# Attention scores as float32 products over 32 rows, in bursts of four row groups, in place of stacked bfloat16 parts

### Which function is being tuned?

```python
h = tok(x)                                    # three-level Haar transform, gates, inverse; 256x256 per image
xn = layernorm(h)                             # b = 32 images, t = 256 tokens, e = 256
k = (xn @ Wk).reshape(b, t, 16, 16).transpose(0, 2, 1, 3)     # 16 heads of 16 numbers
q = (xn @ Wq).reshape(b, t, 16, 16).transpose(0, 2, 1, 3)
v = k                                         # the values are the keys
dot = einsum('bhqd,bhkd->bhqk', q * e**-0.25, k * e**-0.25)
out = einsum('bhqk,bhkd->bhqd', softmax(dot), v)
h = h + out.transpose(0, 2, 1, 3).reshape(b, t, e) @ Wo + bo
n = layernorm(h) * ln_gamma + ln_beta
gamma = max(abs(n)); w_q = clip(round(weight / (mean(abs(weight)) + 1e-5)), -1, 1)
h = h + clip(n * 128 / gamma, ...) @ w_q * (gamma * mean(abs(weight)) / 128)
```

### Which lines change?

Queries and keys stay in SBUF as float32. The keys lie there three times: as projected (`kp`), and in two copies with the even or the odd heads kept (`kx`); in the copies the 16 rows of the other head of a pair hold ones. The queries lie there twice (`qx`), with one head kept and zeros in the other's rows, into which the negated maxima are then written by DMA. A product of 32 rows gives one head's scores. The parts, the DRAM scratch and the stacks go. TensorE works in bursts for two heads: first the four products of token block 0, each in its own group of 32 rows, then the four of block 1. The maxima run 12 heads ahead of the scores, where they ran a whole image ahead (16 heads). The values' transposes and the order of heads follow. The scaling of group 1's coefficients, the tokens of group 1 and the norms of images 2 and 3 come later in the order. The diff, cut to its core:

```diff
-STACK_LOADS = 8
+LEAD = 12
...
-        res = sb("res", [P, EC, 2, T])
-        parts = sb("parts", [P, 2, EC, 2 * PARTS, T], BF16)
-        qs = [sb(f"qs{b}", [P, H, T], BF16) for b in range(2)]
-        ks = [sb(f"ks{b}", [P, H, T], BF16) for b in range(2)]
         parity = sb("parity", [P, 2])
-        kx = sb("kx", [P, EC, T])
-        qx = sb("qx", [P, EC, 2, T])
+        kp = sb("kp", [P, NI, EC, T])
+        kx = sb("kx", [P, NI, EC, 2, T])
+        qx = sb("qx", [P, NI, EC, 2, T])
...
+        ps_m = [pb(f"ps_m{b}") for b in range(2)]
         ps_o = pb("ps_o")
-        ps_a, ps_b = pb("ps_a"), pb("ps_b")
-        ps_y = ps_m + [ps_b]
+        ps_a, ps_b, ps_c = pb("ps_a"), pb("ps_b"), pb("ps_c")
+        ps_y = [ps_c] + ps_m + [ps_b]
...
+                self.xT, self.kT, self.qT = {0: ({14: 2}, {15: 2}, {}), 1: ({3: 3}, {11: 3}, {1: 2, 8: 3})}.get(s, ({}, {}, {}))
+                self.plain_at, self.keys_at, self.queries_at = {1: ({0: 2, 13: 3}, {1: 2, 14: 3}, {2: 2, 10: 3})
+                                                                }.get(s, ({}, {}, {}))
+                self.keys = {7: s + 1} if s + 1 < NI else {}
...
+        def halves_done(i, f):
+            return f + 1 if i == 0 else i + 2
+
+        def place(n):
+            half, parity_of, group = n % H // HC, n % HC // 4, n % 4
+            return n // H, half, parity_of, slice(2 * D * group, 2 * D * (group + 1))
+
+        def pieced(g):
+            return (g // 2 ^ 1) * 2 + g % 2
+
+        def piece_bank(g):
+            return [ps_m[0], ps_m[1], ps_c, ps_s[0]][g % 4] if g < LEAD else ps_m[g % 2]
+
+        def score_bank(n):
+            return (ps_s + ps_m)[n % 4] if n >= H * (NI - 1) + 4 else ps_s[n % 2]
...
         def max_rows(eng, i, half):

-            eng.wait_ge(mlo_ok, 2 * i + half + 1)
-            for part in range(2):
-                eng.dma_start(qs[i % 2][KS + part:KS + part + 1, half * HC:(half + 1) * HC],
-                              mT[:, i % 2, half, part]).then_inc(mrow_in[i % 2], 16)
+            eng.wait_ge(mT_ok, 2 * i + half + 1)
+            for odd in range(2):
+                eng.dma_start(qx[D * (1 - odd):P:2 * D, i, half, odd], mT[4 * odd:4 * odd + 4, i % 2, half]
+                              ).then_inc(mrow_in[i % 2], 16)
...
-        def load(eng, to, i, f, first, size):
-
-            src = parts_dram[i, f, 0]
-            part, head = P * T, HC * T
-            eng.dma_start(to[:, f * HC:(f + 1) * HC].rearrange("p h t -> p (h t)"),
-                          bass.AP(tensor=src.tensor, offset=src.offset + first * part,
-                                  ap=[[head, size * D], [1, head]])).then_inc(stack_in[i % 2][f], 16)
...
+            def max_row(i, half, ps):
                 act.wait_ge(mT_ps, 2 * i + half + 1)
                 if i >= 2:
                     act.wait_ge(mrow_in[i % 2], 64 * (i // 2 - 1) + 32 * (half + 1))
-                copy(mT[:, i % 2, half, 0], ps_b[0:HC, 0:T]).then_inc(mhi_ok, 1)
...
+                copy(mT[:, i % 2, half], ps[0:HC, 0:T]).then_inc(mT_ok, 1)
+
+            def queries(i, f, ps):
+                act.wait_ge(q_ps, halves_done(i, f))
+                here = slice(f, f + 1) if i == 0 else slice(0, EC)
+                size = here.stop - here.start
+                for odd in range(2):
+                    last = copy(qx[:, i, here, odd], ps[:, 0:size * T].rearrange("p (f t) -> p f t", f=size),
+                                parity[:, odd:odd + 1])
+                last.then_inc(qx_ok, 1)
+
+            def keys(i, f, ps):
+                act.wait_ge(kp_ok, halves_done(i, f))
+                here = slice(f, f + 1) if i == 0 else slice(0, EC)
+                size = here.stop - here.start
+                for odd in range(2):
+                    last = act.activation(kx[:, i, here, odd], ps[:, 0:size * T].rearrange("p (f t) -> p f t", f=size),
+                                          ACT.Identity, bias=parity[:, 1 - odd:2 - odd], scale=parity[:, odd:odd + 1])
+                last.then_inc(kx_ok, 1)
...
+            def plain(i, f, ps):
+                dve.wait_ge(k_ps, halves_done(i, f))
+                here = slice(f, f + 1) if i == 0 else slice(0, EC)
+                size = here.stop - here.start
+                dve.tensor_copy(kp[:, i, here], ps[:, 0:size * T].rearrange("p (f t) -> p f t", f=size)
+                                ).then_inc(kp_ok, 1)
...
                 dve.wait_ge(x_in[1], 16)
                 link(forward(dve, seq, 1, 0))
+                link(forward(dve, seq, 1, 1))
                 variance1(0)
                 variance1(1)
                 normalised1(0)
                 normalised1(1)
-                link(forward(dve, seq, 1, 1))
                 link(forward(dve, seq, 1, 2))
                 dve.wait_ge(gprod, 1)
-                rest(0, 0, ps_a)
-                early(0, ps_a)
                 for n in (9, 6, 7, 8, 3, 4, 5):
                     gate_product(1, n)
-                rest(0, 1, ps_b)
-                early(1, ps_b)
+                plain(0, 0, ps_a)
                 gate_product(1, 0)
+                for g in range(4):
+                    piece(g)
                 gate_product(1, 1)
-                rest(1, 0, ps_s[0])
+                plain(0, 1, ps_a)
+                for g in range(4, 8):
+                    piece(g)
+                plain(1, 0, ps_a)
                 gate_product(1, 2, last=True)
-                early_piece(0)
-                early_piece(1)
+                for g in range(8, LEAD):
+                    piece(g)
                 gate_logits(1)
...
+            def piece(g):
+
+                n = pieced(g)
+                i, half, _, _ = place(n)
+                dve.wait_ge(msc_ps, g + 1)
+                if i >= 2 and n % HC in (2, 3) and g % 2 == 0:
                     dve.wait_ge(mT_ps, 2 * (i - 2) + half + 1)
-                scores = ps_m[(H * i + n) % 3][:].rearrange("p (j t) -> p j t", j=2)
-                dve.tensor_reduce(negm[:, i % 2, half, c, 2 * j:2 * j + 2], scores, AX.X, ALU.max, negate=True
+                scores = piece_bank(g)[:].rearrange("p (c t) -> p c t", c=QC)
+                dve.tensor_reduce(negm[:, i % 2, half, :, n % HC], scores, AX.X, ALU.max, negate=True
...
             def slot(t):
                 for h in range(H):
-                    if t.has(1):
-                        piece(t.img(1), h)
+                    if H * t.s + h + LEAD < H * NI:
+                        piece(H * t.s + h + LEAD)
...
             def project(i, f, side, ps):

-                w = w_first if i == 0 else w_attn
+                here = slice(0, T) if i == 0 else slice(f * T, (f + 1) * T)
                 for e in range(EC):
-                    last = pe.matmul(ps[:, side * T:(side + 1) * T], w[:, 1 - side, e, f * P:(f + 1) * P],
-                                     xnT[:, i % 2, e], start=(e == 0), stop=(e == EC - 1))
-                if side == 1:
-                    last.then_inc(qk_ps, 1)
+                    last = pe.matmul(ps[:, here], w_attn[:, 1 - side, e, f * P:(f + 1) * P], xnT[:, i % 2, e],
+                                     start=(e == 0), stop=(e == EC - 1))
+                if i == 0 or f == EC - 1:
+                    last.then_inc((k_ps, q_ps)[side], 1)
...
+                        last = pe.transpose(ps_a[:, (c * EC + f) * P:(c * EC + f + 1) * P],
+                                            kp[:, i, f, c * P:(c + 1) * P], ident[:])
+                last.then_inc(v_ps, 1)
...
+            def piece_free(g):
+
+                i, half, _, _ = place(pieced(g))
+                pe.wait_ge(kp_ok, halves_done(i, half))
+                pe.wait_ge(qx_ok, halves_done(i, half))
+                if 4 <= g < LEAD:
+                    pe.wait_ge(max_ok, g - 3)
+                elif g >= LEAD:
+                    pe.wait_ge(max_ok, g - 1)
+
+            def piece(g, c):
+
+                i, half, odd, rows = place(pieced(g))
+                done = pe.matmul(piece_bank(g)[:, c * T:(c + 1) * T], qx[rows, i, half, odd, c * P:(c + 1) * P],
+                                 kp[rows, i, half], start=True, stop=True)
+                if c == QC - 1:
+                    done.then_inc(msc_ps, 1)
+
+            def score_free(n):
+
+                i, half, _, _ = place(n)
                 if n % HC == 0:
-                    pe.wait_ge(stack_in[i % 2][n // HC], 16 * STACK_LOADS * (i // 2 + 1))
...
+                    pe.wait_ge(kx_ok, halves_done(i, half))
+                    pe.wait_ge(mrow_in[i % 2], 64 * (i // 2) + 32 * (half + 1))
+                if score_bank(n) is score_bank(n - 2) and n >= 2:
+                    pe.wait_ge(exp_ok, n - 1)
+                elif n >= H * (NI - 1) + 8:
+                    pe.wait_ge(exp_ok, n - 3)
+                elif n >= H * (NI - 1) + 4:
+                    pe.wait_ge(exp_ok, H * (NI - 1) + n % 2 + 3)
+
+            def score(n, c):
+
+                i, half, odd, rows = place(n)
```

(171 more changed lines are left out.)

330 lines of the change are left out of this document (74 added, 256 removed).

### What did one profiled run look like?

One profiled execution on the slowest core, in us unless ns is written; L12 is line 12 of the kernel. 1 busy time (PEld: TensorE's weight loads), 2 busy tenths in 40 slices (PEclk: granted clock), 3 DMA queues, 4 the chain that ended last, 5 costly groups with the idle time before them and its releaser, 6 DMA issues.

```text
span 159.6 us, 2635 instructions; the slowest of 8 cores (158.7 to 159.6 us)
## 1 busy us (share of the span) xinstructions
PE 126.8 (79%) x892; PEld 88.5 (55%) x892; DVE 110.6 (69%) x300; ACT 70.2 (44%) x152; POOL 37.8 (24%) x53
## 2 busy tenths in 40 slices
PE   0001898797598999599999688999989889899891
PEld 0001686684475476366775366565656557567780
DVE  2696996689994464937468658958997433358893
ACT  3000500164363013245768675737676767633170
POOL 6000002234259930220252500000224025011100
PEclk9999999999655555559999999999999999999999
DMA  4989314013747986000345675405100000000007
GB/s 149 280 272 340 116 26 105 0 50 105 203 142 203 234 199 184 0 6 2 101 136 164 167 184 134 118 2 147 52 4 2 0 4 4 0 0 4 2 0 263
DMA packets 13570, 16.39 MB, mean 103 GB/s; under 512 B 2164, under 2 KB 10484, under 8 KB 13428
## 3 DMA queue, kind: packets, MB, share of 16 engines
q1 hardware_dynamic: 12916, 15.93, 35.5%
q10 hardware_dynamic: 640, 0.29, 0.8%
HBM read 10.87 MB, written 4.19 MB: 94 GB/s over the span
## 4 chain that ended last, share of the span: by engine, by line
PE 48%; DVE 24%; issue 10%; DMA 7%; POOL 3%; SPq 2%; ACT 2%; ACTq 0%; DVEq 0%; POOLq 0%
PE ps_m L1095 9%; PE ps_o L1124 8%; PE ps_s L1109 6%; DVE prob L716 6%; PE ps_b L1054 4%; PE ps_m L1081 3%; PE ps_m L1253 3%; DMA img<-x 3%; DVE negm L891 3%; PE ps_a L1063 3%; DMA h<-img 3%; SPq L323 2%; PE ps_a L1039 2%; DMA ks<-parts_scratch 2%; DVE negm L776 2%
## 5 line engine op out<-in xcount | busy, mean ns | idle before, releaser
L643 ACT ACTIVATE prob<-ps_s 128x512 f32<-128x512 f32 x64 | 37.2, 600 | 26.1 <-PE ps_s L1109 25.7
L891 DVE TENSOR_REDUCE negm<-ps_m 128x2 f32<-128x512 f32 x48 | 31.4, 683 | 14.3 <-PE ps_m L1081 14.3
L1109 PE MATMUL ps_s<-qs,ks 98*128 98x256 bf16 x128 | 25.2, 285 | 1.1 <-ACT prob L643 0.9
L1081 PE MATMUL ps_m<-ks,qs 96*128 96x256 bf16 x96 | 19.6, 288 | 1.7 <-DMA ks<-parts_scratch 1.7
L1124 PE MATMUL ps_o<-prob,vaug 128*32 128x256 f32 x256 | 17.1, 385 | 0.0
L1109 PEld LDWEIGHTS ps_s<-qs,ks 98*128 98x128 bf16 x128 | 11.3, 101 | 10.3 <-ACT prob L643 5.2
L1095 PE MATMUL ps_m<-kx,qx 32*128 32x256 f32 x64 | 15.8, 619 | 1.2 <-DVE negm L776 1.2
L474 POOL TENSOR_TENSOR parts<-res,parts 128x512 bf16<-128x512 f32 x8 | 10.0, 1250 | 26.6 <-ACT parts L535 26.6
L776 DVE TENSOR_REDUCE negm<-ps_m 128x2 f32<-128x512 f32 x16 | 10.3, 684 | 8.0 <-PE ps_m L1095 8.0
L1142 PE MATMUL ps_o<-gpart,blk 128*128 128x10 f32 x4 | 1.2, 368 | 17.0 <-DVE gpart L716 17.0
L1146 PE MATMUL ps_s<-w_attn,ident 128*128 128x256 f32 x40 | 11.4, 445 | 2.6 <-DVE gate L746 2.3
(11 more groups left out here) (160 smaller groups left out, 229.1 us busy)
## 6 DMA issues: line engine op xcount, KB each, us to landing
qs<-parts_scratch SPq DMA_DIRECT2D x16, 128.0 KB, 2.8
ks<-parts_scratch SPq DMA_DIRECT2D x16, 128.0 KB, 2.7
parts_scratch<-parts SPq DMA_DIRECT2D x6, 256.0 KB, 3.3
gw<-gate_w SPq DMA_DIRECT2D x1, 1152.0 KB, 9.2
img<-x SPq DMA_DIRECT2D x2, 512.0 KB, 7.8
ks<-parts_scratch SPq DMA_DIRECT2D x16, 64.0 KB, 2.7
qs<-parts_scratch SPq DMA_DIRECT2D x16, 64.0 KB, 2.5
out<-prob SPq DMA_DIRECT2D x4, 256.0 KB, 2.2
```

Of the source, the lines that this page charges most:

```text
L643: act.activation(flat(prob[:, h % 8]), ps_s[h % 2][:], ACT.Exp, scale=SCALE).then_inc(exp_ok, 1)
L891: dve.tensor_reduce(negm[:, i % 2, half, c, 2 * j:2 * j + 2], scores, AX.X, ALU.max, negate=True).then_inc(max_ok, 1)
L1081: last = pe.matmul(ps_m[g % 3][:, j * T:(j + 1) * T], qs[i % 2][0:KS, 2 * pair + j, c * P:(c + 1) * P], ks[i % 2][0:KS, 2 * pair + j], sta ...
L1109: last = pe.matmul(ps_s[h % 2][:, c * T:(c + 1) * T], ks[i % 2][0:KM, h, c * P:(c + 1) * P], qs[i % 2][0:KM, h], start=True, stop=True)
```

### How long did it take before?

| what | value |
|---|---|
| time, median of 3 runs | 162.11 us (162.03 to 162.26) |
| the profiled execution's own time | 161.39 us |
| its span on the slowest core | 159.6 us |
| PE busy | 126.8 us (79%) |
| DVE busy | 110.6 us (69%) |
| ACT busy | 70.2 us (44%) |
| POOL busy | 37.8 us (24%) |
| mean granted TensorE clock, all cores | 0.90 to 0.91 |
| DMA packets, MB | 13570, 16.39 |

### Did it help?

Change in run time: +7.5%.

The changed kernel took 174.29 us (median of 4 runs, 174.13 to 174.67) against 162.09 us for the kernel before (4 runs): a ratio of 1.0754, 95% interval 1.0735 to 1.0773. It is slower by 12.2 us.

The account below looks back on a forecast made before the run. It took the late first exponential (scores waiting on DRAM) and TensorE in the slots as the bounds. 51 us to the first exponential + 69 + 20 tail = 140 us span, plus some 2 us: 142.5 us, range 135 to 155.

Parts of the forecast that it names:

- TensorE is the limit in the slots of the kernel before: Slots of the kernel before, 96 to 116 us: TensorE busy 18.97 of 20 us, VectorE 16.84, ScalarE 12.10.
- The new scores cost TensorE about 17 us, at worst 30, so 30 to 44 us go: TensorE's 256 new 32-row score products: about 17 us if four row groups overlap, about 30 at worst; 30 to 44 less.
- 60.6 us of products that go: TensorE products the change removes: 25.2 + 19.6 + 15.8 = 60.6 us of busy time.
- Waits between engines of equal load make about 69 us of 60: Four slots: about 60 us of work for each of three engines; waits between them make about 69 instead of 77.
- The first exponential starts at about 51 us: Ramp: without the trip through DRAM, the first exponential starts at about 51 us, 11 to 12 us earlier.
- the trip through DRAM: Ramp of the kernel before: image 0's scores wait for parts going through DRAM, so the first exponential starts at 62.6 us.
- The tail stays about 20 us: After the last exponential: the remaining time, about 20 us, stays unchanged.
- The strongest way to a slower kernel is the clock: Slots: 32-row products hold the clock at 0.50, TensorE's 15 us a slot double, time near 190 us; unlikely in full.

### Why was the prediction wrong?

The forecast was 142.5 us; the kernel took 174.3 us, where the kernel before takes 162.1. The ramp became 15.4 us shorter, more than forecast. The loss lies in the stretch in which scores, exponentials and maxima run, from the start of the first exponential to the end of the last: it was to shrink from 77 to 69 us and grew from 77.3 to 103.9 us. Two causes made it so, and each was tested by a run. A float32 product over 32 rows costs so much that even four at once do not make TensorE's work smaller. And a burst for two heads waits for all four of its PSUM banks (the buffers that TensorE writes to) at once. That puts the products in series with the evacuations, the exponentials and maxima that read the banks and free them. The runs, each the kernel after with one or two changes:

| kernel | time, us | the stretch, us | TensorE busy in it, us |
|---|---|---|---|
| before | 162.1 | 77.3 | 70.1 |
| after | 174.3 | 103.9 | 79.8 |
| after, a third bank for the products of the maxima | 165.0 | 94.9 | 77.7 |
| after, each head released and issued by itself | 165.4 | 96.0 | 87.2 |
| after, exponentials and maxima over half the columns | 159.6 (one run) | 89.1 | 74.4 |
| after, queries, keys and maxima as bfloat16 | 153.2 (one run) | 84.6 | 62.2 |
| after, bfloat16 and each head by itself | 146.4 | 77.5 | 64.7 |

The last three leave work out: half of each evacuation, or the lower bits of the operands. The bfloat16 operands were worth 21.1 us, the largest effect of one change. Releasing and issuing by head was worth 8.9 us in float32, and a third bank, where products and order stay and the wait for the maxima is looser, 9.3 us.

The steps of the prediction, one by one:

- "TensorE is the limit in the slots of the kernel before." Right: it was busy 70.1 of 77.3 us, VectorE 51.9, ScalarE 49.2.
- "The new scores cost TensorE about 17 us, at worst 30, so 30 to 44 us go." This is the first step that failed, a mis-sized term. 17.1 us was the busy time of the values' products, a line counted 256, and it was taken as the price of 256 products. A float32 product is recorded as two instructions, so the line held 128 products, and 256 at that price are 34 us. Measured: 40.0 us over the span, 35.5 of them in the stretch.
- The other side of that subtraction, 60.6 us of products that go, was too large for the slots. It adds lines whose records overlap; together they cover 50.8 us. And 15.8 of these are the maxima of image 0, which stood in the ramp. In the stretch the old products covered 34.4 us, so TensorE's work on scores and maxima rose there by 1.1 us where 30 to 44 us were to go. Over the whole span TensorE was busy 123.3 us in place of 126.8.

The traces show the exchange at full clock. Before, a head's two score products and the two of a maximum, bfloat16 and one after the other, took 0.45 us (110.93 to 111.38), so two heads 0.90 us:

```profile
110.93 0.39 PE L1109 MATMUL ps_s<-qs,ks 98*128 98x256 bf16 x2
111.16 0.39 PE L1081 MATMUL ps_m<-ks,qs 96*128 96x256 bf16 x2
111.38 0.38 PE L1109 MATMUL ps_s<-qs,ks 98*128 98x256 bf16 x2
```

After, the eight float32 products of two heads start in four steps of 0.21 to 0.29 us, 0.94 us for the four (109.97 to 110.69, and 0.22 for the last); as bfloat16 in the same four row groups they take two steps of 0.12 us. A float32 product over 128 rows and 256 columns takes 0.46 us from its start to the next one's, a bfloat16 one 0.11 us. The first of these is read in the kernel before, where four float32 products (eight records) start at 29.85 us and the next group at 31.68:

```profile
29.85 1.99 PE L1047 MATMUL ps_a<-xnT,w_first 128*128 128x256 f32 x8 [0.26 <-ACT xnT L535]
31.68 0.60 PE L1039 MATMUL ps_s<-ident,xn 128*128 128x128 f32 x4
```

Fourfold overlap of products that cost four times as much ends where it began. By the Trainium skill (FP8 and Floating Point Precision, TensorE Precision Notes) true float32 makes four passes through the array; the 0.46 against 0.11 us here agree.

- "Waits between engines of equal load make about 69 us of 60." This is the second step that failed: 9 us were allowed for waits, and in the stretch TensorE was idle for 24.1 us. The estimate took engines that overlap freely. The diff cuts the banks of the maxima from three to two and asks for four free banks before the first product of a burst. At full clock a turn is 1.15 us of products and then 1.29 us of maxima, 2.66 us in all for two heads. That a third bank, shorter evacuations and shorter products each shortened the stretch, though VectorE and ScalarE were only half busy, is the sign of a series and not of one full engine. The Trainium skill (TensorEngine Tiling (Array Packing), PSUM Bottleneck) warns that after a fourfold gain on TensorE the copy out of PSUM may become the bottleneck; here it did not become it alone, it was added to the products.
- A switch between products over 32 rows and full-height ones had no term in the sum, and it is small. In the kernel after, the full-height product behind a burst starts 0.30 us after the last start of the burst, where the float32 step is 0.22 us:

```profile
80.76 0.38 PE L916 MATMUL ps_m<-kp,qx 32*128 32x256 f32 x2
81.07 0.48 PE L878 MATMUL ps_b<-xnT,w_attn 128*128 128x256 f32 x1
```

That makes about 0.09 us a switch, or 2 us for the 24 such places at full clock. The kernel before had the same 0.09 us before its values' products in column groups (0.20 us in place of 0.11) and none before other full-height ones, so the difference is smaller still. The Trainium skill (TensorEngine Tiling (Array Packing), Key Properties) says that a change of tiling mode drains TensorE; the 0.09 us agree with that, but no run isolated them.

- "The first exponential starts at about 51 us." It started at 47.2. That more came than the forecast 11 to 12 us is in part luck: the kernel before ran at a granted 0.50 (1.2 GHz) from 41.4 to 62.6 us, the kernel after at 1.00 until 49.5 us, and the forecast had no term for that. The diff also moves other work out of the ramp, and no run divides the 15.4 us between these and the trip through DRAM. "The tail stays about 20 us": 21.1.
- "The strongest way to a slower kernel is the clock." It was not the strongest. The clock did fall to half in the stretch, from 49.5 to 63.1 and from 73.4 to 80.2 us, 20.5 us against 9.5 us in the stretch before. Eight cores of the kernel after, with 13.7 to 20.5 us at half clock and stretches of 101.2 to 103.9 us, give an estimate of 0.3 to 0.4 us for each 1 us at half clock, so about 4 of the 26.6 us. From 80.2 us on, the 32-row bursts ran at full clock, and the bfloat16 kernel was faster at a granted 0.80 over its stretch.

The sum in the end: 47.2 + 103.9 + 21.1 = 172.2 us of span, where 51 + 69 + 20 was forecast. What stays open is what the third bank and the release by heads give together in float32, as no run had both, and what holds the last kernel's stretch at 77.5 us with TensorE busy for only 64.7. The kernels with a third bank and with release by heads also spent less time at half clock than the kernel after (13.7 and 17.1 us in place of 20.5); by the estimate above that is 1 to 3 us of what they gave.

### What carries over to other kernels?

Before a per-product price is taken from a group of the profile, divide its count by the number of products that the program issues: a float32 product is two records, and a price per record halves the bill. Overlapping four row groups made up for the fourfold price of float32 here; it gave no gain over stacked full-height bfloat16 products that do the same job. Groups of a profile can overlap, and some lie outside the stage in question, so cut them to the stage before they are added or taken away. And a batch that waits for all its buffers before its first instruction turns double buffering into a serial loop; let every item wait for its own buffer, in the same order. Here the overlap came by itself where the buffers were free; where they were not, some of it was lost (44.3 us of score products in the stretch in place of 35.5), and the kernel was still 8.9 us faster.

### What did the runs show of the hardware?

- Products in different row groups overlap whether or not they are issued as one interleaved burst: issued head by head, four groups started within 0.03 us, and the results came after 1.16 us, against 1.14 us (109.97 to 111.11) for the burst.
- A float32 product is two records in the trace, a bfloat16 one is one: 116 products of 58 heads stand as 232 and as 116.
- Four float32 products over 32 rows in four row groups take two steps of 0.21 to 0.29 us, as one float32 product over 128 rows takes two of 0.21 to 0.32 us (four of them in 1.83 us).
- At a switch from 32-row to full-height products the next start came about 0.09 us late at full clock (0.30 us where the float32 step is 0.22).
- At 1.2 GHz a float32 burst of eight took 2.09 us (49.72 to 51.81), at 2.4 GHz 1.15 us (109.97 to 111.12).
- The granted clock fell to 1.2 GHz at 49.5 us, after TensorE was busy 0.28 of 2 us, and at 73.4 us, after 0.18 of 2 us (70 to 72). It did not fall after 96 to 98 us, where TensorE was busy 0.35 of 2 us, so idle time alone does not tell when it falls. After the first fall it stayed low for 13.7 us, with TensorE busy for 2.00 us in four of the six 2 us windows from 50 to 62 us.
